# Transfers issued inside neighbouring stages, a norm by token tiles, and a new order of turns and weight units in a fused two-layer kernel

**Profiler page.** The page is one execution under the profiler, slowest core; times in us unless marked ns, Lnnn a source line. Parts: engine busy times, 40 slices in busy tenths (PEclk is TensorE's granted clock), DMA queues, the critical chain, the costliest instruction groups (busy, mean ns, idle before and its releaser), DMA issues. The chain is left out here.

```text
span 2721.6 us, 32773 instructions
## 1 busy us (share of the span) xinstructions
PE 2365.4 (87%) x11684; PEld 1610.8 (59%) x11684; DVE 1811.1 (67%) x3564; ACT 1229.0 (45%) x2153; POOL 505.8 (19%) x408
## 2 busy tenths in 40 slices
PE   3679999999999999867987688887888759899998
PEld 2456666666666665645763355645454336678776
DVE  7754676776777789876767656777677833464444
ACT  4443465665666666333440015676667921111111
POOL 7710133333333334410000011101111000000000
PEclk8889999999999999988998898998999869899999
DMA  4320100001000000034420120000000022466662
GB/s 140 119 113 13 36 8 28 28 8 35 8 28 19 18 24 12 8 124 177 171 86 0 63 89 10 6 5 1 10 1 1 1 79 108 161 234 224 226 229 85
DMA packets 47207, 185.95 MB, mean 68 GB/s; under 512 B 6288, under 2 KB 11280, under 8 KB 36304
## 3 DMA queue, kind: packets, MB, share of 16 engines
q1 hardware_dynamic: 47056, 183.97, 18.6%
HBM read 175.04 MB, written 8.91 MB: 68 GB/s over the span
## 5 line engine op out<-in xcount | busy, mean ns | idle before, releaser
L398 PE MATMUL wide_a<-wide_w,ctxT 128*128 128x256 f32 (+1 forms) x2048 | 437.8, 367 | 2.8 <-POOL wide_eps L367 2.8
L398 PEld LDWEIGHTS wide_a<-wide_w,ctxT 128*128 128x128 f32 x2048 | 368.5, 191 | 77.1 <-issue 36.1
L380 POOL TENSOR_TENSOR wide_sums<-wide_sums,wide_s 128x512 f32<-128x512 f32 x224 | 304.1, 1358 | 463.5 <-ACT wide_s L528 450.4
L423 PE MATMUL wide_scores<-wide_q,wide_keysT 128*128 128x512 f32 x512 | 241.8, 611 | 16.1 <-ACT wide_s L524 16.1
L1573 ACT ACTIVATE int_prob<-int_a,int_shift,qscale 128x512 uint8<-128x512 f32 x256 | 199.0, 786 | 108.2 <-PE int_a L1465 107.7
L433 PE MATMUL wide_o<-wide_s,wide_values 128*128 128x512 f32 x512 | 230.8, 594 | 3.5 <-ACT wide_s L528 3.5
L524 ACT COPY wide_s<-wide_scores 128x512 f32<-128x512 f32 x256 | 148.3, 585 | 181.0 <-PE wide_scores L423 166.8
L1654 DVE TENSOR_REDUCE int_peaks<-int_a 128x1 f32<-128x512 f32 x256 | 169.6, 685 | 61.6 <-PE int_a L1465 59.4
L1465 PE MATMUL int_a<-int_keys,qrows 96*128 96x512 bf16 x512 | 166.7, 410 | 39.2 <-DVE int_peaks L1654 32.1
L423 PEld LDWEIGHTS wide_scores<-wide_q,wide_keysT 128*128 128x128 f32 x512 | 88.9, 191 | 153.3 <-ACT wide_s L524 91.8
L586 DVE TENSOR_TENSOR wide_top<-wide_top,wide_s 128x512 f32<-128x512 f32 x240 | 165.5, 690 | 13.0 <-ACT wide_s L524 7.2
(11 more groups left out here) (396 smaller groups left out, 4298.6 us busy)
## 6 DMA issues: line engine op xcount, KB each, us to landing
moe_gate_up<-hbm_m_gu SPq DMA_DIRECT2D x34, 1408.0 KB, 6.3
moe_down<-hbm_m_down_a SPq DMA_DIRECT2D x34, 512.0 KB, 6.9
causal_wqkv<-hbm_wqkv SPq DMA_DIRECT2D x8, 1536.0 KB, 6.7
ctxT<-hbm_ctxT SPq DMA_DIRECT2D x4, 2048.0 KB, 14.7
oproj_raw<-hbm_wproj SPq DMA_DIRECT2D x8, 1024.0 KB, 5.0
ctxT_again<-hbm_ctxT SPq DMA_DIRECT2D x4, 2048.0 KB, 16.8
moe_down<-hbm_m_down_b SPq DMA_DIRECT2D x34, 192.0 KB, 7.4
wide_unit<-hbm_ffn_units SPq DMA_DIRECT2D x24, 256.0 KB, 2.6
```

The source lines that it names most:

```text
L380: ins = pool.tensor_tensor(sums[0][:, :], before, part[:, j, :], ALU.add)
L398: mm = pe.matmul(a[h][:, j, cols], ctxT[:, kc, t * P:(t + 1) * P], w[g % 2][:, kc, cols], start=(kc == 0), stop=(kc == KC - 1))
L423: pe.matmul(sp_[j % 2][:, :], keysT[:, j, :], q[:, :], start=True, stop=True).then_inc(s_s, 1)
```

**Starting point.**

| what | value |
|---|---|
| time, median of three runs (lowest to highest) | 2712.77 us (2705.7 to 2718.26) |
| profiled execution: its time, its span | 2723.34 us, 2721.6 us |
| granted TensorE clock, mean over the span | 0.938 |
| TensorE, VectorE, ScalarE, GpSimd busy | 87%, 67%, 45%, 19% of the span |
| stage `ctx_load`: its first issue; the self attention's first instruction | 130.64 us; 134.09 us |
| transfers ahead of norm 1: first issue; the norm's first statistics | 1228.64 us; 1232.73 us |
| norm 1: first statistics; the last copy's end | 1232.73 us; 1240.31 us |
| FFN: first half of `xT` copied; second half copied; first gate matmul; first exponential | 1440.69; 1445.60; 1445.66; 1454.23 us |
| FFN, one step of VectorE (first pass at 1454.86, eighth at 1531.03) | 10.9 us each |

**Reference program.**

```python
# layer 0
x = x + fp8_proj(concat(gqa(q, k, v),            # self attention, 16 heads on 8 groups
                        gqa(qx, kx, vx)))        # cross attention on the 4096 rows ("wide")
x = x + causal_attention(layernorm(x))           # 16 heads of 128
x = x + mx_ffn(layernorm(x))                     # block of 32: h = silu(mxq(x) @ mxq(gate).T) * (mxq(x) @ mxq(up).T)
                                                 #              mxq(h) @ mxq(down).T
# layer 1
x = x + int8_cross_attention(layernorm(x), ctx)  # 16 heads of 32
x = x + decay_attention(layernorm(x))
x = x + mixture_of_experts(x)                    # 32 experts, 6 for each token
def layernorm(x): m = mean(x); return (x - m) / sqrt(var(x) + 1e-5)
def mxq(t):       s = max(max_abs(block) / 448, 1e-30); return fp8(t / s) * s
```

**Patch.** The three stages that only issue transfers are gone. Their transfers are issued by SyncE within the stage that follows: self attention, norm 1 and norm 3. The clearing of `qrows` in `ctx2` is dropped. The norm works by token tile: each tile has its own root on ScalarE (with the epsilon as its bias), its own transposes and one copy, the first tile's by ScalarE and the second's by VectorE. In the FFN the first gate and up products wait for the first tile's copy alone and stand ahead of the second tile's turn, and at the end the down product of the last step but one stands ahead of the last turn. In the wide stage the weight units lie in steps 0 to 17 without a gap and after that in six of every eight steps, as before; the last half falls in step 57, where it fell in step 65.

```diff
-def layernorm_stage(nc, name, C, x, xT, xn=None, second=None):
+def layernorm_stage(nc, name, C, x, xT, xn=None, loads=None):
...
-        tp = [st.ps(f"tp{i}", [P, 2, TOK]) for i in range(2)]
+        tp = [st.ps(f"tp{t}", [P, KC, P]) for t in range(NT)]
...
+            @block.sync
+            def _(sp):
+                if loads is not None:
+                    loads(sp)
+            @block.gpsimd
+            def _(pool):
+                pool.memset(eps[:, :], EPS).then_inc(s_eps, 1)
...
-                    for t in range(NT):
-                        link(dve.bn_stats(stats[:, t, :], src[:, t, :]))
-                        link(dve.bn_aggr(mv[:, t, :], stats[:, t, :]))
-                    dve.tensor_scalar(veps[:, :], mv[:, :, 1], EPS, None, ALU.add).then_inc(s_var, 1)
-                    dve.wait_ge(s_std, r + 1)
-                    link(dve.reciprocal(rstd[:, :], std[:, :]))
-                    for t in range(NT):
-                        link(dve.tensor_scalar(keep[:, t, :], src[:, t, :], mv[:, t, 0:1], rstd[:, t:t + 1],
-                                               ALU.subtract, ALU.mult))
-                dve.nop().then_inc(s_norm, 1)
-                dve.wait_ge(s_tp, 1)
-                for kc in range(KC):
-                    src = tp[kc // 2][:, kc % 2, :]
-                    if second is None:
-                        link(dve.tensor_copy(xT[:, kc, :], src))
...
+                for t in range(NT):
+                    link(dve.bn_stats(stats[:, t, :], x[:, t, :]))
+                    dve.bn_aggr(mv[:, t, :], stats[:, t, :]).then_inc(s_var, 1)
+                for t in range(NT):
+                    dve.wait_ge(s_std, t + 1)
+                    link(dve.reciprocal(rstd[:, t:t + 1], std[:, t:t + 1]))
+                    dve.tensor_scalar(keep[:, t, :], x[:, t, :], mv[:, t, 0:1], rstd[:, t:t + 1], ALU.subtract, ALU.mult) \
+                       .then_inc(s_norm, 1)
+                dve.wait_ge(s_tp, NT)
+                dve.tensor_copy(xT[:, :, P:], tp[1][:, :, :])
...
+                for t in range(NT):
+                    act.wait_ge(s_var, t + 1)
+                    act.activation(std[:, t:t + 1], mv[:, t, 1:2], ACT.Sqrt, bias=eps[:, 0:1]).then_inc(s_std, 1)
+                act.wait_ge(s_tp, 1)
+                act.copy(xT[:, :, 0:P], tp[0][:, :, :])
...
+                for t in range(NT):
+                    pe.wait_ge(s_norm, t + 1)
+                    for kc in range(KC):
+                        mm = pe.transpose(tp[t][:, kc, :], keep[:, t, kc * P:(kc + 1) * P], C["ident"][:, :])
+                    mm.then_inc(s_tp, 1)
...
 self_attention_stage
+            @block.sync
+            def _(sp):
+                loads(sp)
...
 wide_cross_attention_stage
+    slots = [n for n in range(N) if n <= 2 * QPG + 1 or n % QPG not in (2, 3)][:2 * FFN_EARLY]
...
-                    turn, half = divmod(n - 4, 2)
-                    i = UPG * (turn // 4) + turn % 4
-                    if n >= 4 and turn % 4 < UPG and i < FFN_EARLY:
+                    if n in slots:
+                        i, half = divmod(slots.index(n), 2)
                         (scale_unit, round_unit)[half](i)
...
 ffn_stage
-                    pe.wait_ge(s_c, 2)
+                    pe.wait_ge(s_c, min(n, 1) + 1)
...
                 turn(0)
-                turn(1)
                 for n in range(len(steps)):
                     gate_up(n)
-                    if n >= 1:
-                        turn(n + 1)
+                    turn(n + 1)
                     if n >= 2:
                         down(n - 2)
+                down(len(steps) - 2)
                 turn(len(steps) + 1)
-                down(len(steps) - 2)
                 down(len(steps) - 1)
...
 build_middle (the same in build_int8_attention for ctx2 and in build_fp8_attention for ctx_load)
-            with nc.Block() as block:
-                @block.sync
-                def _(sp):
-                    sp.dma_start(wqkv[0][:, :, :, :], A["wqkv0"][0]).then_inc(s_w[0], 16)
...
+            def loads(sp):
+                sp.dma_start(wqkv[0][:, :, :, :], A["wqkv0"][0]).then_inc(s_w[0], 16)
...
-            layernorm_stage(nc, "ln1", C, x, xT)
+            layernorm_stage(nc, "ln1", C, x, xT, loads=loads)
```

More of the change, by code:

```diff
@@ L115, in layernorm_stage @@
         mv = st.sb("mv", [P, NT, 2])
-        veps = st.sb("veps", [P, NT])
+        eps = st.sb("eps", [P, 1])
         std = st.sb("std", [P, NT])
         rstd = st.sb("rstd", [P, NT])
-        tp = [st.ps(f"tp{i}", [P, 2, TOK]) for i in range(2)]
-        s_var, s_std, s_norm, s_tp, s_dve = (st.sem(n) for n in ("var", "std", "norm", "tp", "dve"))
-        rounds = 2 if second is not None else 1
+        tp = [st.ps(f"tp{t}", [P, KC, P]) for t in range(NT)]
+        s_eps, s_var, s_std, s_norm, s_tp, s_dve = (st.sem(n) for n in ("eps", "var", "std", "norm", "tp", "dve"))
         with nc.Block() as block:
+            @block.sync
[5 more added lines that the diff above has]
+                pool.memset(eps[:, :], EPS).then_inc(s_eps, 1)
             @block.vector
@@ L126, in _ @@
                 link = Chain(dve, s_dve).after
-                for r in range(rounds):
-                    src = x if r == 0 else keep
-                    for t in range(NT):
-                        link(dve.bn_stats(stats[:, t, :], src[:, t, :]))
-                        link(dve.bn_aggr(mv[:, t, :], stats[:, t, :]))
-                    dve.tensor_scalar(veps[:, :], mv[:, :, 1], EPS, None, ALU.add).then_inc(s_var, 1)
-                    dve.wait_ge(s_std, r + 1)
-                    link(dve.reciprocal(rstd[:, :], std[:, :]))
-                    for t in range(NT):
-                        link(dve.tensor_scalar(keep[:, t, :], src[:, t, :], mv[:, t, 0:1], rstd[:, t:t + 1],
-                                               ALU.subtract, ALU.mult))
@@ L138, in _ @@
-                dve.nop().then_inc(s_norm, 1)
-                dve.wait_ge(s_tp, 1)
-                for kc in range(KC):
-                    src = tp[kc // 2][:, kc % 2, :]
-                    if second is None:
-                        link(dve.tensor_copy(xT[:, kc, :], src))
-                    else:
-                        link(dve.tensor_scalar(xT[:, kc, :], src, second[0][:, kc:kc + 1],
-                                               second[1][:, kc:kc + 1], ALU.mult, ALU.add))
+                for t in range(NT):
+                    link(dve.bn_stats(stats[:, t, :], x[:, t, :]))
+                    dve.bn_aggr(mv[:, t, :], stats[:, t, :]).then_inc(s_var, 1)
@@ L148, in _ @@
+                for t in range(NT):
[5 more added lines that the diff above has]
+                dve.tensor_copy(xT[:, :, P:], tp[1][:, :, :])
             @block.scalar
             def _(act):
-                for r in range(rounds):
-                    act.wait_ge(s_var, r + 1)
-                    act.activation(std[:, :], veps[:, :], ACT.Sqrt).then_inc(s_std, 1)
+                act.wait_ge(s_eps, 1)
@@ L161, in _, with self_attention_stage @@
-                mm.then_inc(s_tp, 1)
-def self_attention_stage(nc, C, qT, kT, v, inv_smooth, cat):
+                for t in range(NT):
[3 more added lines that the diff above has]
+                    mm.then_inc(s_tp, 1)
+def self_attention_stage(nc, C, qT, kT, v, inv_smooth, cat, loads):
     scale = D**-0.5
@@ L298, in wide_cross_attention_stage @@
     COLS = 2 * TOK
-    UPG = FFN_EARLY // NG
+    slots = [n for n in range(N) if n <= 2 * QPG + 1 or n % QPG not in (2, 3)][:2 * FFN_EARLY]
     with Stage(nc, "wide") as st:
@@ L344, in store_unit @@
                     sp.dma_start(early[i], unit[i % 2][:, :]).then_inc(s_stored, 16)
[L346 to L350, removed]
-                        if g >= 1:
[L352 to L358, removed]
+                load_unit(0)
+                load_unit(1)
+                for n in range(N):
+                    if n % QPG == 0:
+                        g = n // QPG
+                        if g >= 1:
+                            sp.wait_ge(s_s, 4 * QPG * g)
+                        sp.dma_start(q[:, :], q_dram[:, 2 * g:2 * g + 2, :].rearrange("p h n -> p (h n)")).then_inc(s_ql, 16)
+                        if g + 1 < NG:
+                            if g >= 1:
+                                sp.wait_ge(s_a, 2 * QPG * g)
+                            sp.dma_start(w[(g + 1) % 2][:, :, :], wkv_dram[g + 1]).then_inc(s_w[(g + 1) % 2], 16)
+                    if n - 1 in slots[1::2]:
+                        i = slots.index(n - 1) // 2
+                        store_unit(i)
                         if i + 2 < FFN_EARLY:
                             load_unit(i + 2)
-                store_unit(FFN_EARLY - 1)
                 sp.wait_ge(s_stored, 16 * FFN_EARLY)
@@ L1156, in build_middle @@
             xT = sb("xT1", [P, KC, TOK])
-            with nc.Block() as block:
-                @block.sync
-                def _(sp):
```

(27 more changed lines are left out.)

**After the run.** Change in run time: -1.2%.

The changed kernel took 2682.35 us (median of four runs, 2678.24 to 2683.21) beside 2714.34 us for the kernel before (median of four, 2705.7 to 2718.26). The ratio is 0.9883, with a 95% interval of 0.9857 to 0.9910: 24 to 39 us less, 31.8 us in the middle. The profiled execution took 2678.24 us with a span of 2676.1 us.

A forecast was written before the change was run, and what follows sets the result against it. Nothing overlaps at stage boundaries, VectorE bounds the FFN, and TensorE is full in the wide stage's middle; 12.3 + 8.8 + 5.3 + 8 = 34 us less, so about 2679 us, 8 times in 10 between 2664 and 2696.

The forecast's parts named there:

- the transfer stages: Stages ahead of self attention, norm 1 and norm 3: idle 3.4, 4.1 and 6.3 us closes, together 13.8 us.
- the norms: Norm tails: transposes of the first tile overlap the second's normalisation, one copy per engine; 2.2 us less, four times, 8.8 us.
- the FFN's ends: FFN, bound by VectorE: first exponential some 2 us sooner, end 3.3 us shorter as half the sixteen down matmuls leave; 5.3 us.
- the wide stage: Wide stage's tail: three units leave the stretch where VectorE is busy, early steps have time for them; 8 us.
- The deduction of 1.5 us: Norm 3: ten issues last about as long as the shorter norm, context may land late for the int8 stage; 1.5 us off.
- The way to a slower kernel: Full wide stage: TensorE granted 0.96 instead of 1.00 costs 39 us, ending near 2717 us; chance of slower 0.02.

**Why the prediction was right.**

The forecast was 2679 us, 34 us less, as a sum of four local gains. Measured were 2682.35 us, and 31.8 us less by the ratio (24 to 39); the stretches of the two traces account for 31.1 us. The mechanism held in all four terms, but each was counted a little too large: 13.8 us for the transfer stages, 8.8 for the norms, 5.3 for the FFN's ends and 8 for the wide stage, where 13.3, 6.5, 4.3 and 7.0 us came. That the total came so near is in part luck, for the forecast also took 1.5 us off, for a reason that did not come true.

**The main cause is that engines no longer stand idle at stage boundaries, in the norms, at the ends of the FFN and in the tail of the wide stage, around the same 11684 matmuls.** The largest share is the transfer stages. A stage that only issues transfers held every engine at its barrier until SyncE had issued the last one; from its first issue to the first instruction behind it that took 3.45, 4.09 and 6.34 us in the three places, and inside the stage that follows the same issues run beside the work (0.52, 0.05 and 0.05 us are left). That is 13.3 us by the traces; with the transfers moved alone the kernel took 12.2 us less (interval 8 to 16).

**The deduction of 1.5 us was not the right one.** The forecast feared that the ten issues, about as long as the shortened norm 3, would bring the context late to the int8 stage. The issues ended 0.47 us before the norm's last copy, and the stage's first products start behind the barrier alone. With the whole change these products did lose time, in another way: the first 32 took 6.72 us instead of 3.81 us. With the transfers moved alone they took 3.81 us again, so it is not a consequence of the transfers as such; with the norm and the FFN's order changed alone they took 5.43 us. In the three traced kernels that have the new norm and order they took 5.4 to 6.7 us, in the four without it 3.81 us, so the loss goes with that part. The granted clock of the query stage ahead of them does not tell the cases apart: it was 0.64 with 6.72 us and 0.77 with 5.43 us, but 0.76 in the kernel before and 0.67 with three weight units left out, both with 3.81 us. What sets their time stays open; these 2.9 us are not in the 31.1 us.

**The norm was oversized: 2.2 us was counted four times, 6.5 us in all came.** The forecast let the first token tile's transposes overlap the second's normalisation and put one copy on each of two engines. The copies and transposes by token tile gave most of what was forecast: in norm 1 the stretch from the first normalisation to the last copy fell from 5.05 to 3.30 us, and the barrier by 0.2 us. But the stretch ahead of it grew, from 2.53 to 2.81 us: ScalarE's root now waits for two semaphores, and its table load of 1.28 us moved from the start of the stage to behind the first variance. With one of the two waits taken away the load starts with the stage, that stretch takes 1.79 us, and the norm from its first statistics to its last copy takes 5.1 us instead of 6.1 us. The forecast had not looked at what stands in front of ScalarE's first instruction. The Trainium skill, "ScalarE: Activation LUTs", section "What ACT_TABLE_LOAD costs", gives about 1283 ns for the load, and the trace agrees with 1.28 us; the page adds a drain of about 1380 ns, which these rows do not show, since the root starts 0.02 us after the load.

**The FFN's start was right, its end too large.** The exponential comes 2.0 us sooner, as forecast. At the end 3.3 us were forecast, half of the sixteen down products behind the last turn less a wait for the turned tile's copy, and 2.3 us came. The last eight down products took 5.2 us, 1.2 us more than half of the 7.93 us of the sixteen; at the full clock eight products of that size take 3.60 us in the same trace. Over that end TensorE was granted 0.74 of its clock, against 0.85 before, between its levels of 1.2 and 2.4 GHz. Measured by these 3.60 us, the lower level cost about 0.7 us in the sixteen and 1.6 us in the eight, and half of the old time holds only half of the former. TensorE had stood idle for 3.46 us before the last turn and 0.68 us behind it, and for 7.15 us before that turn in the kernel before; what makes the level fall on the products and not on the turn the runs do not show.

**The wide stage was right in mechanism, 8 us counted and 7.0 us measured.** In the first 808 us of the stage, where TensorE is full, the units cost nothing wherever they lie (808.3 us with 575 or 592 us of VectorE's work). In the tail, from the first to the last maximum of the last group of heads, VectorE was busy for 84.5 of 94.8 us and TensorE waited 14.2 us. With the last three units simply left out of the kernel before, the tail fell from 94.8 to 87.8 us, as it did when they were moved (87.7 and 87.8 us). Of these 7.0 us, 5.3 us are idle time of TensorE and 1.7 us a granted clock of 0.98 instead of 0.95. Moved alone, the units gave 6.5 us in time (2.4 to 10.6).

**The way to a slower kernel did not come.** The forecast had named a granted clock of 0.96 instead of 1.00 through the wide stage. TensorE was granted 1.00 up to the tail before and after, and 0.98 instead of 0.95 in the tail.

The three parts, timed alone, give 12.2 (transfers), 6.5 (units) and 14.4 us (norm and FFN), 33.1 us in sum beside 31.8 us for all together: within the intervals none takes from another. The spans of the two profiled executions differ by 45.5 us; some 12 us of that lie in stages that nobody touched, so a pair of profiles says where time went, and only the repeated runs say how much.

**What to carry to other kernels.**

A stage that only issues transfers cost every engine here the time of all the issues and a barrier more (3.4 us for five issues, 4.1 for seven, 6.3 for ten), so put the issues into the stream of an engine that has nothing to do in the stage that follows, and look whether they fit beside it: ten issues fitted a norm of 6.1 us, and ended last in one of 4.9 us. Work that fills in beside a pipeline belongs where the filling engine has time and not where it is full; leaving the work out for one run shows its price before anybody moves it. After shortening a small stage, look at ScalarE's first instruction: a further wait in front of it can bring a hidden table load into the open, and shortening a wait for one engine soon meets the next one, here the weights of the causal stage.

**What the runs showed of the hardware that was not expected.**

- The self attention, whose computing code is the same in all kernels, took either 66.7 to 67.1 us at a granted clock of 0.79 to 0.80 (the kernel before, the whole change, and the kernels with the units moved alone and with the norm and the FFN changed alone) or 63.1 to 63.2 us at 0.83 to 0.86 (the transfers moved alone, the last units left out, and the whole change with one wait less in the norm). The int8 attention took 618.8 us before, 612.3 us in the whole change, and 613.5 to 615.5 us in the kernels with one part alone or the last units left out. Such differences are as large as a part of the change, and single profiles show them as if they were its doing.
- SyncE took 5.7 us from the first to the last of the ten issues ahead of the int8 stage (1525.21 to 1530.90 us), and 5.5 us in the kernel before (1552.24 to 1557.74 us). In the whole change the data itself still kept the DMA engines at a share of 0.82 in the 23.6 us from 1532.10 us on.
- In these norms the place of the table load followed the waits in front of the root: with one semaphore in front of the root it ran before the wait was over (1215.61 us, variance at 1216.68), with two it ran behind it (1216.42 us, variance at 1216.34).
